# Recommender tower with looked-up and gathered embeddings: the spread row indices go through SBUF, the vectors get a third PSUM bank, the weights are staged in another order

## The chip, the core and the metric

The kernel runs on one core of one Trainium2 chip. The metric is device microseconds (us) of one execution of the program. Of the profile's engines PE is TensorE (PEld its weight loads), DVE is VectorE, ACT is ScalarE, POOL is GpSimd and SP is SyncE.

## The reference

For a batch of 2048 the reference takes one 128-wide row from each of 26 embedding tables and a dense vector of 128, forms all products of pairs among these 27 vectors, and sends the products with the dense vector (once ahead of them, once behind them) through three layers:

```python
e = jnp.stack([tbl_0[ids[:, 0]], ..., tbl_25[ids[:, 25]]], axis=1)     # 2048 x 26 x 128
sd = jnp.einsum('bfd,bd->bf', e, dense)
ss = jnp.einsum('bfd,bgd->bfg', e, e)
z = jnp.concatenate([dense, sd, ss[:, iu, ju]], axis=1)                # iu, ju: i < j
h = jnp.concatenate([z, dense], axis=1)                                # 607 wide
h = jnp.maximum(h @ W_top1 + b_top1, 0.0)                              # 512
h = jnp.maximum(h @ W_top2 + b_top2, 0.0)                              # 256
y = h @ W_top3                                                         # 1
```

Ten tables have 1000 rows each; the others have 1250 to 125000. All is float32.

## The kernel before, in words

The batch is cut into 8 tiles of 256 samples. Every engine's instructions stand in an order written out by hand and wait on semaphores with constant values; nothing is scheduled by a planner. Engines take their instructions strictly in this order.

**Looked-up tables.** The ten small tables stay in SBUF, each as a rounded part `table_hi` and a rest `table_lo`, of 8 chunks of 128 rows. They are read two at a time, so a tile has five pairs (`LB = 5`). For a pair, PE spreads the pair's 2 x 256 indices over all 128 partitions with two matmuls of a one-column selector (`spread`, line 335, into a PSUM tile `ps_i`, of which there are two). DVE then compares them eight times, once for each chunk, with the row numbers of the chunk (`make_onehot`, line 629: 128x512, the row number is a scalar read from SBUF for each partition), and PE multiplies 32 times with the chunks of the tables (`look_up`, lines 351 and 353). The compares come in four units of two, and `onehot` is a ring of four units: it holds just the eight compares of one pair.

**Gathered tables.** POOL fetches rows of the other sixteen tables by indirect DMA, 16 for each half of a tile (`u` = 0, 1), 32 to a tile (line 312). PE transposes them in four blocks of four to a half (`turn`, line 367). A block's rows can be overwritten when it has been transposed.

**Vectors.** Looked-up and transposed blocks go to PSUM tiles `ps_v` (two banks in turn) and from there to the SBUF tile `vectors`. ACT copies the five looked-up blocks and each half's blocks 0 and 2 (line 512), DVE copies blocks 1 and 3 (line 639).

**Products and layers.** `multiply` (line 387) makes all products in four parts of 128 small matmuls. They are copied out (lines 519, 646), sent to HBM (line 225) and read back regrouped by nine DMAs on SP's queue (line 229). The layers of tile t - 1 (lines 397 to 435, PSUM `ps_h`) are computed between the parts of tile t. Activations are split in a rounded and a rest part by ACT and DVE (lines 523 to 540, 658 to 679).

**Staging.** The ten tables, then W_top1's dense rows, then W_top2 are loaded in turn to three staging places. ACT rounds each (`round_item`, line 549) and DVE subtracts (`split_item`, line 685), which frees the place. W_top1's pair rows come last (nine DMAs, line 281). A tile's PE order is: five lookups, transposes of half 0, product part 0, layer 1 (first half), part 1, layer 1 (second half), transposes of half 1, part 2, layer 2, part 3, layer 3. Tile 0 has no layers, and its half 0 is transposed after the third lookup.

## Time and profile before

| | us |
|---|---|
| runs | 475.7, 471.78, 475.15 |
| median | 475.15 |
| profiled execution, its own time | 472.69 |
| its span in the profile | 470.9 |

| engine | busy us | share of the span |
|---|---|---|
| PE | 373.0 | 79% |
| PEld | 328.3 | 70% |
| DVE | 290.1 | 62% |
| POOL | 252.1 | 54% |
| ACT | 115.0 | 24% |

The granted TensorE clock is 0.937 of full speed over the span. The profiled execution's own time is 1.8 us more than its span. Matmuls are pipelined, so a busy PE is not a PE at its peak: the distance from one start to the next tells more than the busy time. All times in rows count from the span's start.

### The profile page before, as it was taken

The numbers are of one execution on the slowest core, as the hardware profiler recorded it, in microseconds if no ns is written. First come the engines' busy times: TensorE is split into PE (matmuls) and PEld (weight loads), VectorE is DVE, ScalarE is ACT, GpSimd is POOL, SyncE is SP. The second block draws the span as 40 slices with busy tenths as digits, with TensorE's granted clock in tenths as the row PEclk, the third lists the DMA queues.
The fourth block names the chain that finished last, engine by engine and source line by source line (L and its number), as shares of the span: only waits on it lengthen the run. The fifth ranks groups of instructions, "written<-read, shape, count | busy, mean of one in ns | idle before, by whom it ended". The sixth has DMA issues, their size and how long they took to land.

```text
span 470.9 us, 14003 instructions
## 1 busy us (share of the span) xinstructions
PE 373.0 (79%) x6304; PEld 328.3 (70%) x6304; DVE 290.1 (62%) x457; ACT 115.0 (24%) x214; POOL 252.1 (54%) x260
## 2 busy tenths in 40 slices
PE   0685761598889986998889888998899788997827
PEld 0674650586879775896779777986788677976726
DVE  3795712896729844396739854894469562973312
ACT  4223111112421142112421133114211331113403
POOL 5777777400777347760777357754776277710000
PEclk9987995699989989799999999999999998999959
DMA  6644325300225111330225112511243022400030
GB/s 215 216 147 134 91 61 149 112 0 1 59 55 165 29 37 52 123 96 0 60 53 162 33 44 59 161 46 34 53 139 81 17 57 62 154 17 4 3 109 1
DMA packets 19599, 36.42 MB, mean 77 GB/s; under 512 B 7036, under 2 KB 12884, under 8 KB 19540
## 3 DMA queue, kind: packets, MB, share of 16 engines
q0 software_dynamic: 8192, 16.79, 13.6%
q1 hardware_dynamic: 9428, 18.21, 11.7%
q8 instruction: 50, 0.82, 0.7%
q10 hardware_dynamic: 1920, 0.52, 0.5%
q14 instruction: 9, 0.07, 0.0%
HBM read 28.42 MB, written 7.09 MB: 75 GB/s over the span
## 4 chain that ended last, share of the span: by engine, by line
DVE 45%; PE 37%; issue 7%; ACT 5%; DMA 4%; SPq 1%; ACTq 1%; DVEq 0%
DVE onehot L629 39%; PE ps_g L387 11%; PE ps_h L397 6%; PE ps_v L367 5%; PE ps_h L398 5%; DVE vectors L639 3%; PE ps_v L351 2%; ACT vectors L512 2%; PE ps_h L415 2%; PE ps_h L429 2%; DMA staging<-in_small_tables 2%; DVE table_lo L685 1%; PE ps_v L353 1%; PE ps_i L335 1%; DMA staging<-in_w_pairs 1%
## 5 line engine op out<-in xcount | busy, mean ns | idle before, releaser
L312 POOL DMA_INDIRECT rows<-in_tbl,idx x256 | 251.9, 984 | 161.7 <-PE ps_v L367 84.2
L629 DVE TENSOR_SCALAR onehot<-ps_i,rown_sb 128x512 fp32r<-128x512 f32 x320 | 213.9, 743 | 11.7 <-PE ps_v L353 6.5
L351 PE MATMUL ps_v<-onehot,table_hi 128*128 128x256 f32 x640 | 172.1, 304 | 25.4 <-DVE onehot L629 21.5
L353 PE MATMUL ps_v<-onehot,table_lo 128*128 128x256 f32 x640 | 161.7, 287 | 0.0
L351 PEld LDWEIGHTS ps_v<-onehot,table_hi 128*128 128x128 f32 x640 | 124.7, 195 | 41.8 <-issue 23.8
L353 PEld LDWEIGHTS ps_v<-onehot,table_lo 128*128 128x128 f32 x640 | 125.0, 195 | 0.0
L512 ACT COPY vectors<-ps_v 128x512 f32<-128x512 f32 x72 | 44.9, 625 | 201.5 <-PE ps_v L353 177.3
L387 PE MATMUL ps_g<-vectors 128*32 128x27 f32 x4096 | 54.2, 197 | 24.5 <-DVE vectors L639 12.5
L387 PEld LDWEIGHTS ps_g<-vectors 128*32 128x32 f32 x4096 | 46.4, 114 | 34.6 <-issue 31.0
L639 DVE COPY vectors<-ps_v 128x512 f32<-128x512 f32 x32 | 22.1, 690 | 44.2 <-PE ps_v L367 44.2
L367 PE MATMUL ps_v<-eye_sb,rows 128*128 128x128 f32 x256 | 38.6, 290 | 12.0 <-ACT vectors L512 10.8
L367 PEld LDWEIGHTS ps_v<-eye_sb,rows 128*128 128x128 f32 x256 | 29.3, 147 | 19.0 <-issue 17.4
L335 PE MATMUL ps_i<-ids_row,pick 10*128 10x256 f32 x80 | 20.9, 342 | 21.8 <-ACT ids_row L556 13.0
L335 PEld LDWEIGHTS ps_i<-ids_row,pick 10*128 10x128 f32 x80 | 12.5, 194 | 29.6 <-issue 9.9
L397 PE MATMUL ps_h<-pairs_hi,w_hi 128*128 128x256 f32 x96 | 24.9, 288 | 8.2 <-ACT pairs_hi L527 8.2
L668 DVE TENSOR_TENSOR r_lo<-work,r_hi 128x256 fp32r<-128x256 f32 x32 | 13.5, 422 | 22.9 <-ACT r_hi L537 22.6
L676 DVE TENSOR_SCALAR work<-work,w_sb 128x256 f32<-128x256 f32 x8 | 3.3, 408 | 37.8 <-ACT work L540 37.8
L646 DVE COPY work<-ps_g 128x432 f32<-128x432 f32 x16 | 9.7, 608 | 26.5 <-PE ps_g L387 26.5
L536 ACT ACTIVATE work<-ps_h,b_sb 128x256 f32<-128x256 f32 x32 | 15.2, 475 | 41.5 <-PE ps_h L415 41.5
L398 PE MATMUL ps_h<-pairs_hi,w_lo 128*128 128x256 f32 x96 | 24.7, 286 | 0.1
L397 PEld LDWEIGHTS ps_h<-pairs_hi,w_hi 128*128 128x128 f32 x96 | 18.7, 195 | 8.4 <-ACT pairs_hi L527 8.4
L397 PE MATMUL ps_h<-r_hi,w_hi 128*128 128x256 f32 x64 | 19.8, 332 | 0.2 <-ACT r_hi L537 0.2
(46 smaller groups left out, 267.9 us busy)
## 6 DMA issues: line engine op xcount, KB each, us to landing
grams_out<-work SPq DMA_DIRECT2D x8, 864.0 KB, 3.8
rows<-in_tbl,idx POOLq DMA_INDIRECT x256, 2.5
staging<-in_small_tables SPq DMA_DIRECT2D x7, 512.0 KB, 3.9
work<-in_small_tables SPq DMA_DIRECT2D x3, 512.0 KB, 5.4
x<-in_dense SPq DMA_DIRECT2D x6, 128.0 KB, 2.8
work<-grams_out SPq DMA_DIRECT2D x8, 78.0 KB
work<-grams_out SPq DMA_DIRECT2D x8, 72.0 KB
staging<-in_w_dense SPq DMA_DIRECT2D x1, 512.0 KB, 5.1
```

Of the source, the lines that this page charges most:

```text
L312: nc.gpsimd.indirect_dma_start(rows[u][:, v, :], None, tables[f], bass.IndirectOffsetOnAxis(ap=idx[:, t, u, f:f + 1], axis=0),).then_inc(r ...
L335: last = nc.tensor.matmul(ps_i[pair % 2][:, h, :], pick[:, l:l + 1].to_broadcast([NL, P]), ids_row[:, tile[1] % 2, :], start=True, stop=True)
L351: nc.tensor.matmul(to, table_hi[:, l, chunk, :], a, start=chunk == 0 and h == 0, stop=False, skip_group_check=True)
L353: last = nc.tensor.matmul(to, table_lo[:, l, chunk, :], a, start=False, stop=chunk == CHUNKS - 1, skip_group_check=True)
L367: last = nc.tensor.transpose(ps_v[bank][:, n * P:(n + 1) * P], rows[u][:, v, :], eye_sb[:])
L387: last = nc.tensor.matmul(ps_g[k % GRAM_BANKS][c * COLUMNS:(c + 1) * COLUMNS, q, 0:VECTORS], vectors[:, first:first + 2 * COLUMNS - 1:2], ...
L397: nc.tensor.matmul(to, w_hi, a_hi, start=first, stop=False)
L398: nc.tensor.matmul(to, w_lo, a_hi, start=False, stop=False)
L512: nc.scalar.copy(to, frm).then_inc(vectors_out[bank], 1)
L536: nc.scalar.activation(r1[:, step % 2, :], frm, ACT.Relu, bias=bias)
L629: last = nc.vector.tensor_scalar(onehot[:, unit % RING, c, :, :], ps_i[pair % 2][:], rown_sb[:, chunk:chunk + 1], None, ALU.is_equal)
L639: nc.vector.tensor_copy(to, frm).then_inc(vectors_out[bank], 1)
```

## The change

**Spread indices.** ACT copies the spread indices from PSUM to a new SBUF tile `spread` (one, not two), and DVE compares from there. `ps_i` becomes one tile. The copy of a pair waits until all compares of the pair before it are made; the next pair's spread matmuls wait for the copy. `ids_row` has one place in place of two, and the next tile's indices are rounded just before the copy of the last looked-up block instead of behind it.

**Banks.** `ps_v` has three banks, numbered through all tiles. The PSUM bank comes from `ps_i`.

**Staging.** W_top2 comes ahead of W_top1's dense rows, which now stage in `work`. The pair rows of W_top1 are rounded and split within tile 1, behind its lookups, no longer ahead of tile 1. ACT issues only two DMAs before it rounds the first indices, the others later.

**Order on DVE and ACT.** In tile 0, DVE makes pair 3's compares before it copies half 0's blocks. In later tiles, the eight compares of the next tile's first pair stand together behind product part 1's copy and ahead of the last two splits of layer 1, no longer two by two between the splits. PE's order by stage stays. The last tile's nine regrouping DMAs are issued five on SP and four on ACT. The product copies wait for the sending to HBM instead of the reading back. `y` lies in `r2`.

```diff
-        ps_v = [psum(f"ps_v{b}", [P, 512]) for b in range(2)]
-        ps_i = [psum(f"ps_i{b}", [P, 2, TILE]) for b in range(2)]
+        ps_v = [psum(f"ps_v{b}", [P, 512]) for b in range(V_BANKS)]        # V_BANKS = 3
+        ps_i = psum("ps_i", [P, 2, TILE])
+        spread = sb("spread", [P, 2, TILE], F32)
...
# tensor
+            def spread_ids(t, pair):
+                before = unit_number(t, pair)                               # t * LB + pair
+                if pair == 0:
+                    pe.wait_ge(looked_rounded, t + 1)
+                if before > 0:
+                    pe.wait_ge(spread_out, before)
...
# scalar
+            def take_spread(t, pair):
+                before = unit_number(t, pair)
+                act.wait_ge(ids_spread, before + 1)
+                if before > 0:
+                    act.wait_ge(onehot_made, before * UNITS)
+                nc.scalar.copy(spread[:], ps_i[:]).then_inc(spread_out, 1)
...
             for t in range(1, tiles):
                 for pair in range(LB):
+                    if pair + 1 < LB:
+                        take_spread(t, pair + 1)
+                    elif t + 1 < tiles:
+                        round_looked(t + 1)
                     block_out(t, pair)
+                if t == 1:
+                    act.wait_ge(w1_in, 16 * len(ROWS))
+                    nc.scalar.copy(w1_hi[:], w1_raw).then_inc(hi_made, 1)
+                    act.wait_ge(small_in, 48)
                 if t + 1 < tiles:
-                    round_looked(t + 1)
+                    take_spread(t + 1, 0)
...
# vector
             def make_onehot(t, pair, n):
                 if n == 0:
-                    dve.wait_ge(ids_spread, t * LB + pair + 1)
+                    dve.wait_ge(spread_out, unit_number(t, pair) + 1)
...
-                    last = nc.vector.tensor_scalar(onehot[:, unit % RING, c, :, :], ps_i[pair % 2][:],
+                    last = nc.vector.tensor_scalar(onehot[:, unit % RING, c, :, :], spread[:],
                                                    rown_sb[:, chunk:chunk + 1], None, ALU.is_equal)
...
-                for m in range(M1):
-                    if t + 1 < tiles:
-                        make_onehot(t + 1, 0, m)
-                    split_r1(t - 1, m)
-                    if m == 1:
-                        gram_out(t, 1)
+                split_r1(t - 1, 0)
+                split_r1(t - 1, 1)
+                gram_out(t, 1)
+                if t + 1 < tiles:
+                    make_onehots(t + 1, 0)
+                split_r1(t - 1, 2)
+                split_r1(t - 1, 3)
...
# end of the last tile: sync, scalar
-            regroup(sp, tiles - 1)
+            regroup_back(sp, t, range(0, len(ROWS), 2))
+            regroup_back(act, t, range(1, len(ROWS), 2))
```

**DVE, tile 0 from pair 3's compares to tile 1's start.** `onehot` rows are the compares (eight to a pair), `vectors` rows copy blocks of half 0 or 1, `w_lo` 128x1024 is W_top2's split and `w_lo` 128x1536 that of W_top1's pair rows. Before:

```order
L685 TENSOR_TENSOR table_lo<-staging,table_hi 128x1024 x2
L639 COPY vectors<-ps_v 128x4x4x16x2 x2
L629 TENSOR_SCALAR onehot<-ps_i,rown_sb 128x512 x8
L685 TENSOR_TENSOR table_lo<-work,table_hi 128x1024
L685 TENSOR_TENSOR table_lo<-staging,table_hi 128x1024
L629 TENSOR_SCALAR onehot<-ps_i,rown_sb 128x512 x8
L654 COPY vectors<-x 128x128x2
L646 COPY work<-ps_g 128x27x16
L639 COPY vectors<-ps_v 128x4x4x16x2 x2
L646 COPY work<-ps_g 128x27x16
L719 TENSOR_TENSOR staging<-staging 128x512
L685 TENSOR_TENSOR wd_lo<-staging,wd_hi 128x512
```

Now, from behind pair 3's compares:

```order
L659 COPY vectors<-ps_v 128x4x4x16x2 x2
L706 TENSOR_TENSOR table_lo<-work,table_hi 128x1024
L706 TENSOR_TENSOR table_lo<-staging,table_hi 128x1024
L645 TENSOR_SCALAR onehot<-spread,rown_sb 128x512 x8
L674 COPY vectors<-x 128x128x2
L735 TENSOR_TENSOR work<-work 128x512
L706 TENSOR_TENSOR w_lo<-staging,w_hi 128x1024
L706 TENSOR_TENSOR wd_lo<-work,wd_hi 128x512
L645 TENSOR_SCALAR onehot<-spread,rown_sb 128x512 x8
L666 COPY work<-ps_g 128x27x16
L659 COPY vectors<-ps_v 128x4x4x16x2 x2
L666 COPY work<-ps_g 128x27x16
```

The copies of half 0's blocks moved behind pair 3's compares; the second row of eight compares in the list now belongs to tile 1 and stands before tile 0's last product copies.

**ACT, the end of tile 1's lookups.** `vectors<-ps_v 128x2x128x2` copies a looked-up block, `128x4x4x16x2` a transposed one. Before:

```order
L588 CAST w_hi<-staging 128x1536
L512 COPY vectors<-ps_v 128x2x128x2 x5
L556 CAST ids_row<-ids_raw 10x256
L512 COPY vectors<-ps_v 128x4x4x16x2 x2
L523 CAST x_hi<-x 128x256
```

Now:

```order
L559 COPY spread<-ps_i 128x512
L504 COPY vectors<-ps_v 128x2x128x2
L552 CAST ids_row<-ids_raw 10x256
L504 COPY vectors<-ps_v 128x2x128x2
L606 CAST w_hi<-staging 128x1536
L559 COPY spread<-ps_i 128x512
L504 COPY vectors<-ps_v 128x4x4x16x2 x2
L515 CAST x_hi<-x 128x256
```

A copy of spread indices stands ahead of each block's copy, the index rounding is before the last looked-up block, and W_top1's rounding is inside the tile.

## Rows read from the trace of the kernel before

**Rows 1.** The page: busy time by engine, and the chain that ended last by engine.

```profile
PE 373.0 (79%) x6304; PEld 328.3 (70%) x6304; DVE 290.1 (62%) x457; ACT 115.0 (24%) x214; POOL 252.1 (54%) x260
...
DVE 45%; PE 37%; issue 7%; ACT 5%; DMA 4%; SPq 1%; ACTq 1%; DVEq 0%
```

**Rows 2.** Groups by form: count | busy us, mean ns | idle before, releasers.

```profile
L629 DVE TENSOR_SCALAR onehot<-ps_i,rown_sb 128x512 fp32r<-128x512 f32 x320 | 213.9, 743 | 11.7 <-PE ps_v L353 6.5 <-PE ps_i L335 5.1
...
L512 ACT COPY vectors<-ps_v 128x512 f32<-128x512 f32 x72 | 44.9, 625 | 201.5 <-PE ps_v L353 177.3 <-PE ps_v L367 24.2
...
L668 DVE TENSOR_TENSOR r_lo<-work,r_hi 128x256 fp32r<-128x256 f32 x32 | 13.5, 422 | 22.9 <-ACT r_hi L537 22.6 <-issue 0.3
...
L685 DVE TENSOR_TENSOR table_lo<-staging,table_hi 128x1024 fp32r<-128x1024 f32 x7 | 8.4, 1217 | 2.7 <-ACT table_hi L549 2.7
```

**Rows 3.** Windows, tile 3: length, busy by engine, granted clock, DMA share, GB/s.

```profile
195.67:245.65 49.98, 44.63 (x789) 39.12 (x789) 33.97 (x56) 12.60 (x25) 27.94 (x29) 1.00 0.24 68
```

**Rows 4.** Timeline, tile 3's lookups: start us, us, what, count [idle before <-releaser].

```profile
195.67 0.49 PE L335 MATMUL ps_i<-ids_row,pick 10*128 10x256 f32 x2
200.12 0.50 PE L335 MATMUL ps_i<-ids_row,pick 10*128 10x256 f32 x2
...
197.42 21.16 DVE L629 TENSOR_SCALAR onehot<-ps_i,rown_sb 128x512 fp32r<-128x512 f32 x32 [1.27 <-PE ps_v L353]
```

**Rows 5.** Source lines of DVE's two SBUF-only forms: ns min/median/max.

```profile
L676 DVE TENSOR_SCALAR work<-work,w_sb x8: 352/354/592, 137.3 to 466.3; 128x256 f32<-128x256 f32 x8
...
L654 DVE COPY vectors<-x x8: 284/285/329, 55.1 to 398.3; 128x256 f32<-128x256 f32 x8
```

**Rows 6.** Timeline, one gather (POOL) and the DVE instruction that overlaps it.

```profile
341.41 0.94 POOL L312 DMA_INDIRECT rows<-in_tbl,idx  x1 [0.30 <-issue]
...
341.92 0.55 DVE L676 TENSOR_SCALAR work<-work,w_sb 128x256 f32<-128x256 f32 x1 [4.68 <-ACT work L540]
```

**Rows 7.** Timeline of PE, tile 3: transposes and product parts of both halves.

```profile
220.84 0.49 PE L335 MATMUL ps_i<-ids_row,pick 10*128 10x256 f32 x2 [0.99 <-ACT ids_row L556]
...
222.71 1.14 PE L367 MATMUL ps_v<-eye_sb,rows 128*128 128x128 f32 x8 [0.36 <-ACT vectors L512]
224.69 1.53 PE L387 MATMUL ps_g<-vectors 128*32 128x27 f32 x128 [0.83 <-DVE vectors L639]
...
236.58 1.40 PE L367 MATMUL ps_v<-eye_sb,rows 128*128 128x128 f32 x8 [0.66 <-ACT vectors L512]
238.81 1.61 PE L387 MATMUL ps_g<-vectors 128*32 128x27 f32 x128 [0.83 <-DVE vectors L639]
```

**Rows 8.** Timeline, start and tile 0: ACT, DVE and POOL.

```profile
5.16 1.28 ACT L556 ACT_TABLE_LOAD   x1 [5.16 <-issue]
...
7.90 5.36 DVE L629 TENSOR_SCALAR onehot<-ps_i,rown_sb 128x512 fp32r<-128x512 f32 x8 [5.14 <-PE ps_i L335]
...
41.70 0.69 DVE L639 COPY vectors<-ps_v 128x512 f32<-128x512 f32 x1 [4.35 <-PE ps_v L367]
...
49.84 5.35 DVE L629 TENSOR_SCALAR onehot<-ps_i,rown_sb 128x512 fp32r<-128x512 f32 x8
...
45.57 0.94 POOL L312 DMA_INDIRECT rows<-in_tbl,idx  x1 [0.30 <-issue]
```

**Rows 9.** Timeline, from tile 0 to tile 1: PE, DVE, ACT and SP's queue.

```profile
71.11 0.79 PE L335 MATMUL ps_i<-ids_row,pick 10*128 10x256 f32 x2
87.42 0.55 PE L351 MATMUL ps_v<-onehot,table_hi 128*128 128x256 f32 x1 [15.52 <-DVE onehot L629]
...
84.20 1.76 DVE L685 TENSOR_TENSOR w_lo<-staging,w_hi 128x1536 fp32r<-128x1536 f32 x1 [8.77 <-ACT w_hi L588]
...
82.70 1.47 ACT L588 CAST w_hi<-staging 128x1536 fp32r<-128x1536 f32 x1 [8.53 <-DMA staging<-in_w_pairs]
...
73.97 3.14 SPq L281 DMA_DIRECT2D staging<-in_w_pairs  x9
```

**Rows 10.** Timeline, behind the last tile: the nine regrouping DMAs.

```profile
450.88 3.15 SPq L229 DMA_DIRECT2D work<-grams_out  x9
```

More of the change, by code:

```diff
@@ L66 @@
 STEPS = M1 + M2 + 1
-FIRST_TILE = (0, 0)
-FREE = 1
-SPREAD_AFTER = [0, -UNITS] + [(pair - 1) * UNITS for pair in range(2, LB)]
 def gathers(g):
@@ L356, in look_up @@
                         last.then_inc(onehot_used, 1)
-                last.then_inc(turned[bank], 1)
-            def turn(tile, u):
-                for g in range(GB):
-                    b = turned_block(u, g)
-                    bank = bank_of(tile, b)
-                    each = 16 * len(gathers(g))
-                    pe.wait_ge(rows_in[u][g], times(tile, each, each))
-                    bank_free(tile, b)
-                    for n, v in enumerate(gathers(g)):
-                        last = nc.tensor.transpose(ps_v[bank][:, n * P:(n + 1) * P], rows[u][:, v, :], eye_sb[:])
-                    last.then_inc(turned[bank], 1)
@@ new lines, in look_up, with turn @@
+                if pair == LB - 1 and t + 1 < tiles:
+                    spread_ids(t + 1, 0)
+            def turn(t, u, some):
+                for g in some:
+                    number = number_of(t, turned_block(u, g))
+                    pe.wait_ge(rows_in[u][g], (t + 1) * 16 * len(gathers(g)))
+                    bank_free(number)
+                    for n, v in enumerate(gathers(g)):
+                        last = nc.tensor.transpose(ps_v[number % V_BANKS][:, n * P:(n + 1) * P], rows[u][:, v, :],
+                                                   eye_sb[:])
+                    last.then_inc(turned[number % V_BANKS], 1)
@@ new lines, in layer2 @@
+            def layer2(t, m):
+                c = slice(m * P, m * P + P)
+                to, done = step_free(t, M1 + m)
+                for k in range(M1):
+                    if m == 0:
+                        number = step_number(t, k)
+                        pe.wait_ge(layer_read[number % 2], number // 2 + 1)
+                    with_high(to, w2_hi[:, k, c], w2_lo[:, k, c], r1_hi[:, k, :], first=k == 0)
+                if m == 0:
+                    pe.wait_ge(r1_split, t * M1 + M1)
+                for k in range(M1):
+                    last = nc.tensor.matmul(to, w2_hi[:, k, c], r1_lo[:, k, :], start=False, stop=k == M1 - 1)
+                last.then_inc(done, 1)
@@ L446, in _, with layer3 @@
+            def layer3(t):
+                to, done = step_free(t, M1 + M2)
+                pe.wait_ge(r2_weighted, t * M2 + M2)
+                nc.tensor.matmul(to[0:1], ones[:], r2[:, M2 - 1, :], start=True, stop=True).then_inc(done, 1)
             pe.wait_ge(picks_made, 1)
-            spread(FIRST_TILE, 0)
-            lookups(FIRST_TILE, range(0, 3))
+            spread_ids(0, 0)
+            for pair in range(3):
+                look_up(0, pair)
             pe.wait_ge(eye_in, 16)
-            turn(FIRST_TILE, 0)
@@ L480, in by_position @@
+            for m in range(M1):
+                layer1(tiles - 1, m)
+            for m in range(M2):
+                layer2(tiles - 1, m)
+            layer3(tiles - 1)
         def by_position(a):
```

431 lines of the change are left out of this document (207 added, 224 removed).

## The prediction, made before the changed kernel was run

> **What bounds the kernel now.** I read the page first. PE is busy 79% and DVE 62% of the span, but the chain that ended last lies 45% on DVE and 37% on PE [rows 1]: both bound, in different places. The groups say where DVE's part comes from: 320 compares of 743 ns, 213.9 us, nearly never waiting [rows 2]. Then the timeline of one undisturbed tile (tile 3, 49.98 us at full clock [rows 3]). Its lookups run from the spread at 195.67 to the last looked-up matmul at 220.84 - 0.99 = 219.85 [rows 4, 7], 24.2 us. The first pair, whose compares are already made, takes PE 200.12 - 195.67 = 4.45 us [rows 4]; that is PE's own pace. DVE makes the 32 compares of the other four pairs in 21.16 us, 0.66 us from start to start (each overlaps the next by 0.08), 5.3 us a pair [rows 4]. So the lookups end at DVE's pace. Behind them PE waits at a row of small stops: 0.99 for rounded indices, 0.36 and 0.66 for a bank that ACT empties, 0.83 twice for the last block's copy [rows 7]. The one large stop is 15.52 us ahead of tile 1, where W_top1's pair rows are loaded, rounded and split before DVE makes tile 1's first compares [rows 9].
>
> **The compare.** It now reads SBUF and writes SBUF, with its scalar in SBUF. No such instruction of 512 elements is in the trace; these rows bound it. DVE's subtractions with two inputs take 422 ns for 256 elements and 1217 for 1024 [rows 2]: 795 / 768 = 1.04 ns an element and a fixed part of 157. The compare from PSUM fits the same rate: 743 = 157 + 530 + 56 for its scalar. But the copy within SBUF takes 285 for 256 [rows 5] = 157 + 128, half that rate, and the multiply with a scalar from SBUF, the nearest form, takes 354 (median) [rows 5], 69 more. At half the rate the compare costs 354 + 256 x 0.52 = **490**; if it fell back to the full rate for its added elements, 354 + 265 = 620; if the source made no difference, 743; below 354 it can't be. I take 490, since both rows with one SBUF input show the half rate. From start to start that is 490 - 80 = 0.41 us, 3.3 us for a pair's eight instead of 5.36.
>
> **Lookups, tiles 1 to 7.** DVE has to wait for ACT's copy of the next spread, a PSUM read of 128x512 like ACT's 625 ns block copy [rows 2]. One `spread` tile puts it in series: 3.3 + 0.1 (last overlap) + 0.62 + two handovers of about 0.05 = 4.1 us a pair, under PE's 4.45. It sits on the path only where this exceeds PE's pace. So PE's pace holds: 5 x 4.45 = 22.25 instead of 24.2, **-1.9 a tile**. ACT's 40 copies (25 us) fall in its idle time: it is busy 12.60 of 49.98 [rows 3].
>
> **Transposes.** Half 0: the 0.99 wait goes, because the indices are rounded before the last block's copy; the third bank removes the 0.36. The last block still needs block 0's bank, and ACT has the spread copy ahead of it. Walked from the last lookup: block copy until 0.65, spread copy 1.2, block 0's copy 1.8, PE's block 3 2.4, DVE's copy and start of the product 3.4. Before it was 224.69 - 219.85 = 4.84 [rows 7]: **-1.4**. Half 1: 0.66 goes; DVE's eight compares now stand in one piece before the last two splits, 3.3 us, and just finish when layer 1's last output comes: **-0.7**. Together -4.0 a tile, seven times: **-28**. In tile 1, W_top1's rounding (1.47) and split (1.76) [rows 9] come between lookups and block copies: **+1.3**, partly hidden behind the transposes.
>
> **Start, tile 0 and the step to tile 1.** DVE's compares begin at 7.90 since ACT issues seven DMAs before its table load at 5.16 [rows 8]; with two ahead they begin near 5.7 (-2.2). Five times eight compares take 5 x 2.05 less (-10.3). The wait of 4.35, and another 0.95 like it, for transposed blocks [rows 8] goes, as pair 3's compares stand ahead (-5.3). Tile 0's last compare, 49.84 + 5.35 = 55.2 [rows 8], comes at 37.4; I add 1.6 because the tables arrive at the DMAs' pace: 39. From there, PE took 71.90 - 55.2 = 16.7 to tile 1's spread [rows 8, 9]. This stays, and about 2 are added: half 1's gathers land only 2.5 behind 45.57 + 0.94 [rows 8], at 49, and DVE now has the splits of W_top2 (1.22) and the dense rows, and tile 1's first compares, ahead of the product copy. Tile 1's lookups start at 58 rather than 87.42: **-29.4**. This is the largest term; the 15.52 [rows 9] is half of it.
>
> **End.** The last nine DMAs take SP's queue 3.15 [rows 10], 0.35 each; five take 1.8: **-1.35** of the 8.54 that ACT waits.
>
> **Sum.** 472.7 - 28 + 1.3 - 29.4 - 1.35 = 415. The profiled execution lies 2.5 under the median of the runs; I forecast **417** for the median.
>
> **Gathers.** POOL needs 32 gathers a tile, each 0.94 + 0.30 [rows 6], 40 us. In 50 this has 10 to spare, in 46 only 6. The compares in their new form are the kind of which one was stretched when it met a gather: 0.55 rather than 0.35, while the gather kept its 0.94 [rows 6]; the longest was 592 [rows 5]. Two of eight were stretched by about 0.2. A pair's eight compares would so lose up to 8 x 0.05 = 0.4: 4.5 us, still PE's pace, as the ring gives DVE some 2 us of advance. The Trainium skill ("SBUF — State Buffer", Who interferes with whom) says that GpSimd and a DVE instruction in a two-port mode hold a shared port in turn, the later one fully blocked. The trace agrees in one direction, the stretched multiply; no row shows it for a gather under a train of compares. By that rule each gather that meets compares would wait for one to end, which is the second rival.
>
> **Rivals.**
> 1. *The compare stays at 743.* For it: no 512-element compare from SBUF is in the trace. Against: both one-input SBUF rows. Then the single spread tile costs: 8 x 0.66 + 0.08 + 0.62 + 0.15 = 6.1 a pair, lookups 26.7 (+2.5); half 1 waits for compares in one piece (+1.3), half 0 keeps -1.4. 7 x 2.4 = +17, +1.3, the step to tile 1 only -24, end -1.35: **465**.
> 2. *Gathers become the bound.* If those that meet compares (about 18 of a tile's 32) wait for one each, 0.3 to 0.49, a tile needs 40 + 5 to 9 = 45 to 49. From 46 on PE waits for rows. At 49, with the start 3 later, 415 + 7 x 3 + 3 = **440**.
> 3. *Gathers starve, and the kernel becomes slower.* If a gather gets through only when DVE stops for the spread copy, once a pair, 5 pass in the lookups' 22 us instead of 18, and 13 x 1.25 = 16 us are missing: 56 a tile. 415 + 7 x 10 = **485**. It decides from a mean above 1.7 us for each gather from start to start (54 us a tile). Against: gathers under single SBUF copies kept 0.94.
> 4. *The start shrinks less*, because the tables' loads, 5 MB, compete with the gathers and set tile 0: 15 of the 29 remain, **430**.
>
> **Chances.** Forecast 0.62 (own range 404 to 430, from 4 us for the starting phase, 1 us a tile for half-clock stretches and compares between 0.38 and 0.46); rival 1 0.10, rival 2 0.15, rival 3 0.04, rival 4 0.09. The range 404 to 450 leaves out rivals 1 and 3, a little of 2, and a few hundredths below. One percent is about what a measurement of this kernel tells from no change. Faster by more: 0.90; within: 0.05; slower: 0.05.
>
> **What would show it.** Compares of about 490 ns; PE's spreads 4.45 us apart through all five pairs; no wait for rounded indices; tile 3 at 46 us; tile 1's first lookup near 58; POOL starting a gather each 1.25 to 1.35 us. Compares above 700, gathers above 1.5 us apart, or PE waiting for `rows` would prove me wrong.

## The result, and the profile after

The changed kernel takes **427.33 us** in the median of four runs (424.27 to 430.71), beside 475.42 (471.78 to 483.11) before. The ratio is 0.899, with a 95% interval of 0.889 to 0.909. I had forecast 417 us, and 404 to 450 as the range. The profiled execution of the changed kernel is the slowest of the four, 430.71 us (its span is 428.9); ratios, differences between runs and the times of the experiments leave such slow executions out, so that the changed kernel counts there with 426.04. Where its tile 0 matters below, a second trace with the same tile 0 (span 423.0, experiment x8_one_queue) stands beside it.

The page of the changed kernel, busy time by engine and the chain that ended last, to be held against [rows 1]:

```profile
PE 358.3 (84%) x6304; PEld 328.4 (77%) x6304; DVE 216.8 (51%) x457; ACT 136.8 (32%) x254; POOL 274.1 (64%) x260
...
PE 68%; POOL 10%; issue 8%; DVE 8%; DMA 3%; ACT 2%; ACTq 0%; SPq 0%; POOLq 0%
```

DVE's part of the chain has gone from 45% to 8%. What took its place is PE, which was wanted, and POOL with 10%, which had no part in the chain before. POOL's busy time has also grown by 22 us, from 252.1, although it does the same 256 gathers. Its group and that of the compares, with count, busy time, mean ns and idle time:

```profile
L312 POOL DMA_INDIRECT rows<-in_tbl,idx x256 | 273.9, 1070 | 102.9 <-issue 76.2
...
L645 DVE TENSOR_SCALAR onehot<-spread,rown_sb 128x512 fp32r<-128x512 f32 x320 | 140.1, 492 | 32.6 <-ACT spread L559 17.7 <-PE ps_v L354 11.3
```

The compare fell from 743 ns [rows 2] to 492, where I had worked out 490. Tile 3, a tile at full clock, as the window of it (length, then busy time of PE, PEld, DVE, ACT, POOL, the granted clock, the DMA share and GB/s), and the same for the whole stretch of tiles 1 to 7, first after and then before:

```profile
169.27:215.24 45.97, 42.87 (x789) 38.96 (x788) 25.31 (x56) 15.36 (x30) 30.42 (x30) 1.00 0.27 76
...
69.80:404.33 334.53, 304.24 (x5513) 279.45 (x5512) 175.17 (x378) 107.53 (x208) 219.81 (x214) 0.97 0.26 74
```

```profile
87.42:446.57 359.15, 319.22 (x5512) 281.29 (x5512) 238.18 (x383) 87.34 (x173) 186.39 (x194) 0.97 0.22 62
```

PE now works 42.87 of 45.97 us; before it was 44.63 of 49.98 [rows 3]. The seven tiles gave 24.6 us.

The timeline of the changed kernel's tile 3 (start, length, what, count, then the idle time before it and what ended it), PE and DVE:

```profile
169.27 0.50 PE L332 MATMUL ps_i<-ids_row,pick 10*128 10x256 f32 x2
173.72 0.49 PE L332 MATMUL ps_i<-ids_row,pick 10*128 10x256 f32 x2
...
182.62 0.49 PE L332 MATMUL ps_i<-ids_row,pick 10*128 10x256 f32 x2
...
190.92 0.49 PE L332 MATMUL ps_i<-ids_row,pick 10*128 10x256 f32 x2
194.43 1.75 PE L383 MATMUL ps_g<-vectors 128*32 128x27 f32 x128 [0.98 <-DVE vectors L659]
...
205.11 1.47 PE L368 MATMUL ps_v<-eye_sb,rows 128*128 128x128 f32 x12
206.81 0.63 PE L368 MATMUL ps_v<-eye_sb,rows 128*128 128x128 f32 x4 [0.23 <-ACT vectors L504]
208.27 1.82 PE L383 MATMUL ps_g<-vectors 128*32 128x27 f32 x128 [0.83 <-DVE vectors L659]
```

```profile
171.03 3.79 DVE L645 TENSOR_SCALAR onehot<-spread,rown_sb 128x512 fp32r<-128x512 f32 x8 [1.19 <-PE ps_v L354]
175.53 3.64 DVE L645 TENSOR_SCALAR onehot<-spread,rown_sb 128x512 fp32r<-128x512 f32 x8 [0.71 <-ACT spread L559]
```

PE's spreads stand 4.45 us apart (the one at 190.92 is the next tile's, behind two pairs), and PE never stops in the lookups. DVE waits 0.71 for each copy of the spread indices. That is the series I had feared; it keeps PE's pace, as the trains start 4.4 to 4.5 us apart (175.53 - 171.03 = 4.50). There is no wait for rounded indices, and one bank wait of 0.23 is left ahead of half 1's last block.

**The start is where the gain is missing.** Tile 1's lookups begin at 69.8 (66.5 in the second trace), not at 58. PE waits there for gathered rows, twice; these are the last blocks of half 0 and half 1 of tile 0:

```profile
35.64 1.11 PE L368 MATMUL ps_v<-eye_sb,rows 128*128 128x128 f32 x4 [7.69 <-DMA rows<-in_tbl,idx]
...
61.31 1.12 PE L368 MATMUL ps_v<-eye_sb,rows 128*128 128x128 f32 x4 [6.11 <-DMA rows<-in_tbl,idx]
```

POOL and DVE in the same stretch:

```profile
8.77 3.80 POOL L312 DMA_INDIRECT rows<-in_tbl,idx  x1 [0.30 <-issue]
...
24.36 5.93 POOL L312 DMA_INDIRECT rows<-in_tbl,idx  x1 [0.31 <-issue]
...
55.54 0.94 POOL L312 DMA_INDIRECT rows<-in_tbl,idx  x1 [0.30 <-issue]
```

```profile
24.63 2.36 DVE L706 TENSOR_TENSOR table_lo<-staging,table_hi 128x1024 fp32r<-128x1024 f32 x2
26.91 3.26 DVE L645 TENSOR_SCALAR onehot<-spread,rown_sb 128x512 fp32r<-128x512 f32 x8
```

A gather that takes 0.94 alone [rows 6] lasts 5.93 us. It starts just ahead of two splits and ends at 30.29, which is 0.12 behind the last of eight compares (26.91 + 3.26 = 30.17). The windows up to the end of the 32nd gather give POOL's busy time in gathers (then the clock, the DMA share and GB/s), before and after:

```profile
0.00:46.52 46.52, 34.05 (x32) 0.89 0.58 180
```

```profile
0.00:56.49 56.49, 44.10 (x32) 0.91 0.57 168
```

Tile 0's 32 gathers cost POOL 10.05 us more, and the last one ends 9.97 later. POOL had next to no idle time but the 0.30 between gathers, so nothing absorbed it. The last gather, issued at 55.54, also landed late: its rows were there at 61.30, 5.8 us after, where I had counted 3.4 (0.94 and 2.5 to land). The 2.5 in the profile of the kernel before runs from the issue, so I had counted the 0.94 twice, and the row should have been there after 2.5. W_top1's nine loads had been issued from 51.32 on.

### The profile page after: what moved, and what is told of

It is laid out like the page before. It is cut to its first block, busy times and chain, and to the rows that moved or that the text cites. A ratio compares the mean times of both kernels' runs of the same rounds, so it can differ in the third digit from the quotient of the medians.

```text
span 428.9 us, 14089 instructions
## 1 busy us (share of the span) xinstructions
PE 358.3 (84%) x6304; PEld 328.4 (77%) x6304; DVE 216.8 (51%) x457; ACT 136.8 (32%) x254; POOL 274.1 (64%) x260
## 3 DMA queue, kind: packets, MB, share of 16 engines
q0 software_dynamic: 8192, 16.79, 15.5%
## 4 chain that ended last, share of the span: by engine, by line
PE 68%; POOL 10%; issue 8%; DVE 8%; DMA 3%; ACT 2%; ACTq 0%; SPq 0%; POOLq 0%
PE ps_v L352 17%; PE ps_v L354 16%; PE ps_g L383 12%; POOL rows L312 10%; PE ps_h L395 6%; PE ps_h L396 5%; DVE onehot L645 4%; PE ps_v L368 3%; PE ps_i L332 3%; DVE vectors L659 3%; PE ps_h L426 2%; PE ps_h L412 2%; DMA rows<-in_tbl,idx 1%; PE ps_h L432 1%; DMA grams_out<-work 1%
## 5 line engine op out<-in xcount | busy, mean ns | idle before, releaser
L312 POOL DMA_INDIRECT rows<-in_tbl,idx x256 | 273.9, 1070 | 102.9 <-issue 76.2
L352 PE MATMUL ps_v<-onehot,table_hi 128*128 128x256 f32 x640 | 164.3, 295 | 0.0
L645 DVE TENSOR_SCALAR onehot<-spread,rown_sb 128x512 fp32r<-128x512 f32 x320 | 140.1, 492 | 32.6 <-ACT spread L559 17.7
L383 PE MATMUL ps_g<-vectors 128*32 128x27 f32 x4096 | 55.8, 200 | 29.7 <-issue 14.2
L383 PEld LDWEIGHTS ps_g<-vectors 128*32 128x32 f32 x4096 | 47.8, 116 | 40.3 <-issue 36.8
L368 PE MATMUL ps_v<-eye_sb,rows 128*128 128x128 f32 x256 | 34.9, 281 | 16.7 <-DMA rows<-in_tbl,idx 13.8
L368 PEld LDWEIGHTS ps_v<-eye_sb,rows 128*128 128x128 f32 x256 | 28.3, 143 | 20.9 <-DMA rows<-in_tbl,idx 14.4
L395 PE MATMUL ps_h<-pairs_hi,w_hi 128*128 128x256 f32 x96 | 26.3, 299 | 7.6 <-ACT pairs_hi L519 7.6
L559 ACT COPY spread<-ps_i 128x512 f32<-128x512 f32 x40 | 23.3, 583 | 18.9 <-PE ps_i L332 10.8
L396 PE MATMUL ps_h<-pairs_hi,w_lo 128*128 128x256 f32 x96 | 26.1, 297 | 0.0
L511 ACT COPY work<-ps_g 128x432 f32<-128x432 f32 x16 | 8.3, 519 | 50.3 <-PE ps_g L383 40.7
```

The lines of the kernel that those rows point to most:

```text
L312: nc.gpsimd.indirect_dma_start(rows[u][:, v, :], None, tables[f], bass.IndirectOffsetOnAxis(ap=idx[:, t, u, f:f + 1], axis=0),).then_inc(r ...
L352: nc.tensor.matmul(to, table_hi[:, l, chunk, :], a, start=chunk == 0 and h == 0, stop=False, skip_group_check=True)
L368: last = nc.tensor.transpose(ps_v[number % V_BANKS][:, n * P:(n + 1) * P], rows[u][:, v, :], eye_sb[:])
L383: last = nc.tensor.matmul(ps_g[k % GRAM_BANKS][c * COLUMNS:(c + 1) * COLUMNS, q, 0:VECTORS], vectors[:, first:first + 2 * COLUMNS - 1:2], ...
L395: nc.tensor.matmul(to, w_hi, a_hi, start=first, stop=False)
L396: nc.tensor.matmul(to, w_lo, a_hi, start=False, stop=False)
```

## The experiments

**x1_port: gathers alone against trains of one kind.** A kernel of its own: eight gathers a phase, and beside them in turn nothing, a train of compares from PSUM, one of compares from SBUF, one of subtractions of two 128x1024 inputs, a mix as in tile 0, loads of 512 KB, and loads with an SBUF train. It computes nothing of the reference.

```diff
+            for phase in range(PHASES):
+                if phase == 1:
+                    compares(16, ps_i)
+                if phase in (2, 6):
+                    compares(26, spread)
+                if phase == 3:
+                    subtracts(9)
+                if phase == 4:
+                    for _ in range(2):
+                        subtracts(2)
+                        compares(8, spread)
+                # phases 5 and 6: four loads of 512 KB on SP
```

> A kernel of its own, not the tower: POOL fetches eight times 128 rows in each of seven phases while DVE and SP do one thing each: (0) nothing, (1) 16 compares from PSUM back to back, (2) 26 compares from SBUF back to back, (3) 9 subtractions of 128x1024 with two SBUF inputs, (4) twice: two such subtractions and eight compares from SBUF, (5) SP loads 4 x 512 KB with DVE idle, (6) SP loads 4 x 512 KB under 26 compares from SBUF. The output is zeros. Theory A (DVE's SBUF instructions hold what a gather needs): gathers take 0.94 us in phases 0, 1 and 5; in phase 2 one gather lasts until the train of compares ends (up to 10 us), in phase 3 and 4 gathers of 2 to 6 us. Theory B (the table loads hold the gathers up): phases 2 and 3 stay at 0.94 us, phase 5 and 6 show gathers of 2 us and more.

POOL's and DVE's timeline of it: one gather and the train that it ran under, for compares from PSUM, compares from SBUF, subtractions, the mix, the loads alone (a gather without a train), and compares from SBUF with loads.

```profile
21.46 10.63 DVE L87 TENSOR_SCALAR onehot<-ps_i,rown_sb 128x512 fp32r<-128x512 f32 x16 [12.54 <-DMA rows<-in_tbl,idx]
25.39 0.94 POOL L72 DMA_INDIRECT rows<-in_tbl,idx  x1 [0.30 <-issue]
...
33.02 10.38 DVE L87 TENSOR_SCALAR onehot<-spread,rown_sb 128x512 fp32r<-128x512 f32 x26 [0.93 <-DMA rows<-in_tbl,idx]
36.30 1.28 POOL L72 DMA_INDIRECT rows<-in_tbl,idx  x1 [0.30 <-issue]
...
46.75 10.30 DVE L96 TENSOR_TENSOR rest<-high,low 128x1024 fp32r<-128x1024 f32 x9 [3.35 <-DMA rows<-in_tbl,idx]
49.09 1.97 POOL L72 DMA_INDIRECT rows<-in_tbl,idx  x1 [0.30 <-issue]
...
69.05 3.55 POOL L72 DMA_INDIRECT rows<-in_tbl,idx  x1 [0.30 <-issue]
69.34 2.35 DVE L96 TENSOR_TENSOR rest<-high,low 128x1024 fp32r<-128x1024 f32 x2
...
80.81 0.94 POOL L72 DMA_INDIRECT rows<-in_tbl,idx  x1 [0.31 <-issue]
...
91.00 10.38 DVE L87 TENSOR_SCALAR onehot<-spread,rown_sb 128x512 fp32r<-128x512 f32 x26 [16.15 <-DMA rows<-in_tbl,idx]
94.29 7.22 POOL L72 DMA_INDIRECT rows<-in_tbl,idx  x1 [0.30 <-issue]
```

Under compares from PSUM a gather keeps its 0.94, and under loads alone too. Under compares from SBUF each takes 1.28, so the train as such doesn't shut it out. Under long subtractions with two SBUF inputs it takes 1.97. In the mix, one that starts ahead of the subtractions takes 3.55. With loads beside the SBUF train, one of the three gathers that met it took 7.22 us, up to 0.13 behind the end of the train (101.51 against 101.38). DVE was never slowed: 26 compares took 10.38 us in either phase, 0.40 a piece, whether or not loads ran. So the gather is the one that pays here, and how much depends on what else runs. The loads of the last phase had landed by 99.68, when SP sent the output behind its wait for them; the gather of 7.22 us ended 1.8 us after that, so its end followed the train's. Neither theory of the expectation came true as it stood: no gather lasted to the end of the train without loads, and the loads alone delayed none. The Trainium skill ("SBUF — State Buffer", Who interferes with whom) says that whoever issues first holds the shared ports for the whole instruction while the other fully blocks. The 1.28 agree with that: 0.34 more than alone, and the compares follow each other at 0.40. The Trainium skill ("SBUF — State Buffer", A bandwidth-pool intuition that's wrong) puts the end of such a block at about 115 ns behind DVE's end. The two long cases agree (0.12 and 0.13), though they ran to the end of a whole train and not of one instruction. The Trainium skill ("SBUF — State Buffer", Who interferes with whom) also infers that subtractions with two inputs leave the making of a gather's descriptors alone. The 1.97 does not decide that, as each gather here also reads its row numbers (`idx`) from SBUF, and no run separates the two.

**x2_psum_compare: the staging and the order alone.** Compares read PSUM again, with two `ps_i` and therefore two vector banks.

```diff
-V_BANKS = 3
+V_BANKS = 2
-                    last = nc.vector.tensor_scalar(onehot[:, unit % RING, c, :, :], spread[:],
+                    last = nc.vector.tensor_scalar(onehot[:, unit % RING, c, :, :], ps_i[unit_number(t, pair) % 2][:],
```

> The changed kernel with its staging and orders, but with the compares from PSUM again: two ps_i, two vector banks, no copy to SBUF. Theory A: tile 0's gathers are as before (half 0 done by 24 us rather than 34), compares 743 ns, lookups at 5.3 us a pair again; tile 1 starts near 63 us, tiles as before or 0.5 us longer: about 450 us in all. Theory B: the gathers of tile 0 stay as late as in the changed kernel, tile 1 starts at 70 or later: 458 us. If nearly all the gain were from the staging: 430.

Measured: 466.98 us, ratio to the kernel before 0.987 (0.978 to 0.996). Its window up to the 32nd gather, and its waits (us in total, times, longest):

```profile
0.00:47.94 47.94, 35.56 (x32) 0.89 0.62 186
```

```profile
PE ps_v L368 <- DVE vectors L655: 19.9, 10, 2.7
...
PE ps_v L368 <- ACT vectors L504: 11.6, 17, 2.9
```

Tile 1's lookups start at 67.9, so the staging gives 19.5 us at the start without the new compare. But a mean tile is 1.9 us longer than before (53.2 against 51.3): eight compares of 742 ns in one piece hold up DVE's block copies, and PE waits for these (19.9 us in all, 0.5 before). The SBUF compare with its third bank is then worth 40.9 us (466.98 - 426.04), and all of it lies behind the start: tile 1 began at 69.8 and 66.5 with SBUF compares, and at 67.9 without. The gathers need 35.6, 1.5 more than before. The run lies 17 above theory A's 450, mostly because the tiles grew by 1.9 us and not by 0.5, and because tile 1 starts 5 later than it said.

**x3_two_banks: the third bank taken back.**

```diff
-V_BANKS = 3
+V_BANKS = 2
```

> The changed kernel with two vector banks instead of three. My theory: each half's transposes wait for a bank again (0.36 and 0.66 us a tile) and the last copy comes later: 0.9 to 1.4 us a tile, 7 to 10 us in all, 434 to 437 us. Rival (the ACT and DVE copies behind the transposes set the time anyway): within 2 us of the changed kernel.

Measured: 432.62 us, ratio 0.913 (0.904 to 0.922), 6.6 above the changed kernel. The two intervals overlap, but its executions begin at 430.42, and those of the changed kernel that count end at 428.61. The theory had 7 to 10 us, the rival under 2. The bank waits are back in its tile 3:

```profile
196.79 1.14 PE L368 MATMUL ps_v<-eye_sb,rows 128*128 128x128 f32 x8 [0.36 <-ACT vectors L504]
...
211.28 0.63 PE L368 MATMUL ps_v<-eye_sb,rows 128*128 128x128 f32 x4 [0.67 <-ACT vectors L504]
```

**x4_tile0_psum: tile 0's compares from PSUM, all others from SBUF.**

```diff
-                    last = nc.vector.tensor_scalar(onehot[:, unit % RING, c, :, :], spread[:],
+                    last = nc.vector.tensor_scalar(onehot[:, unit % RING, c, :, :], (spread if t else ps_i)[:],
```

> The changed kernel, but in tile 0 alone the compares read the spread indices from PSUM; the next spread then waits for the compares. Theory A: no gather of tile 0 is held up by a train of compares; half 0's gathers end by 27 us rather than 34, half 1's by 48 rather than 56, tile 1 starts near 62 rather than 69.8: 418 to 422 us, although DVE has 10 us more to do in tile 0. Theory B: gathers as late as in the changed kernel, tile 1 at 70 or later: 427 to 432 us.

Measured: 423.35 us, ratio 0.895 (0.886 to 0.903); tile 1 starts at 67.6.

```profile
0.00:47.61 47.61, 35.24 (x32) 0.86 0.61 186
```

This one edit takes 8.9 of the 10.05 us off the gathers and both waits for rows off PE. It shows that the SBUF compares of tile 0 cost the gathers that time. (The second wait has a further reason to go: W_top1's loads are issued at 55.31 in this run, 8 us after the last gather was done.) Yet tile 1 begins only 2.2 earlier than in the profiled execution, and 1.1 later than in the second trace: DVE's compares are now 2.05 us longer a pair, and PE waits for them. The interval of the ratio overlaps with that of the changed kernel.

**x5_w1_later: W_top1's loads held back.**

```diff
             sp.wait_ge(lo_made, W2 + 1)
+            sp.wait_ge(products, 3)
             for n, r in enumerate(ROWS):
```

> The changed kernel, with the nine loads of W_top1's pair rows held back until tile 0's third product part is made, so that they no longer run beside the last gathers of tile 0. In the changed kernel half 1's last gather was issued at 55.5 us and its rows came at 61.3, 5.8 us later, while the nine loads had been issued near 51.5. Theory L (the loads delay the landing of these rows): the rows come at 58 to 59, PE's 6.1 us wait for them shrinks to 3 or 4, tile 1's lookups start at 66.5 to 67.5 instead of 69.8, and the run is 2 to 3 us faster than the changed kernel, near 425. Rival (the landing is late for another reason, or what follows it is bound by DVE's and ACT's work for W_top2 and the dense rows): tile 1 still starts at 69 to 70 and the time stays at 427 within 1.5; if W_top1's pair rows then come too late for tile 1's layer, ACT waits behind tile 1's lookups and the time rises to 429 to 432.

Measured: 423.66 us, ratio 0.894 (0.886 to 0.902). PE at half 1's last block in it, and in x8_one_queue, where the loads come early:

```profile
55.96 0.65 PE L369 MATMUL ps_v<-eye_sb,rows 128*128 128x128 f32 x4 [1.42 <-DMA rows<-in_tbl,idx]
```

```profile
58.09 1.12 PE L368 MATMUL ps_v<-eye_sb,rows 128*128 128x128 f32 x4 [4.82 <-DMA rows<-in_tbl,idx]
```

The last gather starts at 53.40 here and at 52.29 there, and the rows come 2.6 and 5.8 us after. So the loads beside it cost 3.2 us of landing. It is the same in every trace in which PE waits for these rows: 5.0 to 6.2 in the five with the loads early, 2.5 to 2.6 in the four with them late. Tile 1 starts at 64.4. In the time of the whole kernel this is 2.4 us less than the changed kernel's, and the intervals overlap.

**x6_w1_early: W_top1's rounding and split back ahead of tile 1.**

```diff
             gram_out(0, 3)
+            split_item(W1, w1_lo[:], w1_raw, w1_hi[:])
+            dve.wait_ge(small_in, 48)
+            make_onehots(1, 0)
...
-                if t == 1:
-                    split_item(W1, w1_lo[:], w1_raw, w1_hi[:])
-                    dve.wait_ge(small_in, 48)
```

> The changed kernel, with the rounding and splitting of W_top1's pair rows and tile 1's first compares back ahead of tile 1, in the order of the kernel before; everything else as changed. Theory S (this move alone takes away the large stop ahead of tile 1): the stop comes back, 8 to 12 us ahead of tile 1's first looked-up matmul, tile 1's lookups start at 78 to 82 instead of 69.8, tiles 2 to 7 are unchanged, and the run takes 435 to 439. Rival (the rest of tile 0 sets the start, so that the loads have landed by then and the move is worth little): the start comes 2 to 4 us later, and the run takes 429 to 431.

Measured: 426.0 us, ratio 0.897 (0.890 to 0.904). My theory fell: undoing this move costs nothing. The stop ahead of tile 1 in it, and the issue of the loads:

```profile
67.66 0.55 PE L352 MATMUL ps_v<-onehot,table_hi 128*128 128x256 f32 x1 [2.58 <-DVE onehot L644]
```

```profile
46.77 4.29 SPq L283 DMA_DIRECT2D staging<-in_w_pairs  x9
```

The loads go out at 46.77, against 73.97 before [rows 9], because W_top2's split frees their place early. By the end of tile 0 they have long landed, and nothing has to wait for them.

**x9_w2_late and x10_w1_both_back: the other half, and both.** x9 moves W_top2's and the dense rows' rounding and splits behind tile 0's last product part, so the loads go out late, but W_top1 is still split inside tile 1. x10 does this and x6's edit.

```diff
-            split_item(W2, w2_lo[:].rearrange("p k n -> p (k n)"), staged[W2 % STAGES],
-                       w2_hi[:].rearrange("p k n -> p (k n)"))
-            split_item(WD, wd_lo[:], wd_raw[:, 0:UPPER1], wd_hi[:])
             make_onehots(1, 0)
             gram_out(0, 1)
             block_out(0, turned_block(1, 1))
             block_out(0, turned_block(1, 3))
             gram_out(0, 3)
+            split_item(W2, w2_lo[:].rearrange("p k n -> p (k n)"), staged[W2 % STAGES],
+                       w2_hi[:].rearrange("p k n -> p (k n)"))
+            split_item(WD, wd_lo[:], wd_raw[:, 0:UPPER1], wd_hi[:])
```

> The changed kernel, with W_top2's and the dense rows' rounding and splitting behind tile 0's last product part, where they stood before; so W_top1's nine loads are issued near 68 us instead of 48 to 51. Their rounding stays inside tile 1, behind its lookups. Theory E (the large stop before the change came from loads issued late AND used ahead of tile 1; either half of the change alone takes it away): no stop comes back. The loads land near 77, ahead of the end of tile 1's lookups near 88, tile 1's lookups start at 64 to 66, as in the run with the loads delayed, and the run takes 422 to 426. Rival (only early loads take the stop away): ACT waits in tile 1 for the loads behind its lookups, 5 us or more, and the run takes 430 or more.

> The changed kernel, with both parts of the staging order undone: W_top2's and the dense rows' splits behind tile 0's last product part, and W_top1's rounding and split and tile 1's first compares ahead of tile 1. Theory E (each part alone suffices, both undone bring the stop back): PE waits 13 to 16 us ahead of tile 1's first looked-up matmul, as before (15.52 there), tile 1's lookups start at 78 to 81, and the run takes 437 to 441, 12 to 14 above the run with one part undone. Rival (the order of staging is worth little beside the faster compares): the stop is under 6 us and the run stays below 432.

Measured: x9 419.92 us, ratio 0.885 (0.879 to 0.891); x10 432.7, ratio 0.914 (0.907 to 0.920). PE in x9 and in x10:

```profile
55.06 0.66 PE L368 MATMUL ps_v<-eye_sb,rows 128*128 128x128 f32 x4 [1.84 <-DMA rows<-in_tbl,idx]
```

```profile
76.89 0.55 PE L352 MATMUL ps_v<-onehot,table_hi 128*128 128x256 f32 x1 [14.02 <-DVE onehot L644]
```

And ACT in x10, then in x9, at W_top1's rounding:

```profile
72.69 1.47 ACT L598 CAST w_hi<-staging 128x1536 fp32r<-128x1536 f32 x1 [8.64 <-DMA staging<-in_w_pairs]
```

```profile
87.54 1.46 ACT L606 CAST w_hi<-staging 128x1536 fp32r<-128x1536 f32 x1
```

With both undone the stop is back, 14.02 us (15.52 before), and ACT waits 8.64 for the loads as it did then (8.53). With one undone there is no such stop. The four medians:

| | split inside tile 1 | split ahead of tile 1 |
|---|---|---|
| loads early | 426.04 (the changed kernel) | 426.0 (x6) |
| loads late | 419.92 (x9) | 432.7 (x10) |

Either half alone removes the stop, so the second adds nothing to that. What the early loads do add is a cost: rows that land 3.2 us later, and two more splits beside the last gathers. x9 starts tile 1 at 63.2 and has, with x11, the lowest time. Its interval of the ratio just overlaps with that of the changed kernel (up to 0.891, from 0.889), and lies under that of x8_one_queue (from 0.894), whose start is the changed kernel's. So a gain of 6 us is likely and not shown beyond doubt. My expectation had the mechanism; x10's time lies 4 below it, because its tile 1 starts at 76.9, not 78 to 81, and its tile 1 isn't lengthened by W_top1's split (48.4 against 51.4 in x9).

**x7_pauses: pauses in tile 0's trains.**

```diff
-                    last = nc.vector.tensor_scalar(onehot[:, unit % RING, c, :, :], spread[:],
+                    last = nc.vector.tensor_scalar(onehot[:, unit % RING, c, :, :], (ps_i if t == 0 and n == 0 else spread)[:],
```

> The changed kernel, with the first two of each pair's eight compares reading the indices from PSUM in tile 0 alone, so that the train of two-port compares there has a pause of about 1.5 us in each pair. Theory P (gathers of tile 0 are starved by long unbroken trains of two-port instructions while loads run): the gather of 5.93 us becomes 3 or less, half 0's last gather ends 2 to 4 us earlier than 34.0, PE's wait of 7.7 us for half 0's rows shrinks by as much, tile 1 starts at 67 to 68.5 and the run takes 423 to 426. Rival (the order and landing of the loads set tile 0): the gathers move, tile 1's start does not, and the run takes 427 or, by 40 more compares' worth of 0.25 us less what is hidden, up to 429.

Measured: 423.86 us, ratio 0.892 (0.886 to 0.899). The time is in the first theory's range, but the trace doesn't bear it out.

```profile
0.00:54.74 54.74, 42.39 (x32) 0.94 0.59 174
```

The gathers still need 42.4 us: the one of 5.93 has become four of 2.7. Half 0's last gather ends at 32.9, 1.1 earlier and not 2 to 4. PE waits 5.28 and 6.11 for rows. Tile 1 starts at 67.2, which is in the first theory's range too, but no better than the 66.5 of the second trace, whose tile 0 has no pauses. It is settled neither way whether these help; the start of the unchanged tile 0 itself moves by 3 us between two executions.

**x8_one_queue: the last nine DMAs all on SP.** Its tile 0 is that of the changed kernel.

```diff
-            regroup_back(sp, t, range(0, len(ROWS), 2))
+            regroup_back(sp, t, range(len(ROWS)))
-            regroup_back(act, t, range(1, len(ROWS), 2))
```

> The changed kernel, with all nine regrouping DMAs of the last tile on SP's queue, as in the kernel before. By my prediction's term the split over two queues is worth 1.35 us, so the run would take 428.7. The rival, by the two traces: the landing of the last DMA came 4.8 us behind the first issue before and 4.4 us after, so only 0.4 to 0.5 us are gained by the split, as the transfers and not the issues set most of it: the run takes 427.8, which cannot be told from the changed kernel, and its trace shows nine issues in 3.1 us and a DMA wait of 8.4 to 8.5 instead of 7.9.

Measured: 427.66 us, ratio 0.901 (0.894 to 0.909), not to be told from the changed kernel. The end of the changed kernel, with both queues, and then of this one:

```profile
408.56 1.66 SPq L239 DMA_DIRECT2D work<-grams_out  x5
408.56 1.75 ACTq L239 DMA_DIRECT2D work<-grams_out  x4
412.92 0.83 ACT L519 CAST pairs_hi<-work 128x768 fp32r<-128x768 f32 x1 [7.91 <-DMA work<-grams_out]
```

```profile
402.74 3.15 SPq L239 DMA_DIRECT2D work<-grams_out  x9
407.98 0.83 ACT L519 CAST pairs_hi<-work 128x768 fp32r<-128x768 f32 x1 [8.79 <-DMA work<-grams_out]
```

From first issue to the rounding it is 4.36 us on two queues and 5.24 on one (4.90 before). The issues got 1.4 shorter, the landing 0.5 to 0.9.

The window up to the 32nd gather is the second measurement of that tile 0, with the long gather at 3.55 instead of 5.93:

```profile
0.00:53.24 53.24, 40.63 (x32) 0.91 0.60 178
```

**x11_later_pauses: x5 and x7 together.** The diff is theirs.

> The changed kernel with two edits together: W_top1's loads held back until tile 0's third product part is made, and the first two of each pair's eight compares of tile 0 reading PSUM. If the two act on different waits (half 1's landing, half 0's starved gathers) their gains add: tile 1's lookups start at 61 to 63, the run takes 419 to 422. If half 0's delay only moves into half 1's (POOL's total of gathers sets tile 0), tile 1 starts at 64 to 65 and the run takes 423 to 424, as with the first edit alone.

Measured: 419.74 us, ratio 0.888 (0.881 to 0.895). The time would suit the sum of two gains, but tile 1 starts at 66.0, later than in x5 alone (64.4), and the gathers need 43.7 us. The start does not show the pauses adding anything. The intervals of this run and x5 overlap.

**x12_w2_late_mix: x9, and tile 0's first three pairs from PSUM.**

```diff
-                    last = nc.vector.tensor_scalar(onehot[:, unit % RING, c, :, :], spread[:],
+                    last = nc.vector.tensor_scalar(onehot[:, unit % RING, c, :, :], (spread if unit_number(t, pair) > 2 else ps_i)[:],
```

> The changed kernel with W_top2's and the dense rows' splits behind tile 0's last product part (as in the run with them late), and tile 0's first three pairs compared from PSUM; pairs 3 and 4 and all later tiles compare from SBUF. In tile 0 the first 32 gathers took POOL 44.1 us in the changed kernel, 41.0 with the splits late, 35.2 with all of tile 0's compares from PSUM. Theory G (gathers held up under tile 0's SBUF compares while tables load are what PE waits for): their sum falls to 36 to 38 us, the 32nd ends at 48 to 50 instead of 53.5, both waits for rows (5.2 and 1.8 us) go, tile 1's lookups start at 60.5 to 62.5 instead of 63.2, and the run takes 417 to 419. Rival (DVE is the next bound of tile 0: three pairs' compares cost it 3 x 2.05 = 6 us more, just as much as PE waited for rows): the gathers get faster all the same, but PE waits for compares instead, tile 1 starts at 63 to 65, and the run takes 420 to 422.

Measured: 424.14 us, ratio 0.894 (0.890 to 0.899).

```profile
0.00:50.27 50.27, 37.89 (x32) 0.93 0.59 177
```

The rival held in the trace, though the time lies 2 above its range. The gathers fell to 37.9 and end 3.2 earlier than in x9, both waits for rows are gone, and PE waits for compares and block copies instead; tile 1 starts at 63.3, as in x9 (63.2). POOL and DVE bound tile 0 at nearly the same time, so easing one at the cost of the other gives nothing. The median is 4 us above that of x9, but the intervals of the two ratios overlap (0.890 to 0.899 and 0.879 to 0.891), and the two profiled executions are only 1.5 us apart. Of these, tiles 1 and 2, 1.8 us longer together, hold all. What lengthens them stays open.

## Why the prediction was right and where it was not

**Right: the compare, the lookups, the transposes.** The compare's 490 by bounds from two other forms was measured at 492. Lookups in tile 3 take 21.7 us (169.27 to 190.99), 2.5 less than before where I had 1.9. PE's pace of 4.45 holds, but it includes the spread for the next pair, and the last pair's is made behind the lookups: they take 4 x 4.45 and 3.9, not 5 x 4.45. From the last lookup to the product it is 3.5 us for half 0 (forecast 3.4), and 3.2 for half 1 (205.11, where the transposes start, to 208.27; before, 234.88 to 238.81, so 0.8 less, forecast 0.7). Tile 3 is 45.97, forecast 46. Part of that closeness is luck: these three pieces give 4.6 us and not the 4.0 forecast, and the product parts and layers between them, which I had left as they were, take 0.6 longer (10.7 from half 0's product to half 1's transposes, 10.2 before; 7.0 behind half 1, 6.8 before). Why they do stays open. x3 shows the bank's share, 6.6 us of the whole.

**Nearly: seven tiles.** -26.7 was forecast, -24.6 measured. Tiles 2, 4 and 6 are longer than tile 3 by 2.5 to 3.6: each has one more stop of 2.2 to 2.6 within a product part and a stretch at half clock behind it. PE's row in tile 2:

```profile
162.24 0.41 PE L383 MATMUL ps_g<-vectors 128*32 128x27 f32 x25 [2.56 <-issue]
```

I had allowed for stretches at half clock in the range, not in the sum. The kernel before had long tiles too (its mean is 51.3, its tile 3 49.98), so tile 3 was too good a measure for all seven.

**Wrong: the start, -29.4 forecast, -17.6 measured** (-20.9 in the second trace). This term holds 11.8 of the 15.5 us by which the sum was off (57.5 forecast in all, 42.0 measured from span to span). Two steps of it failed, and each is about half. First, I let tile 0's last compare come at 39; it came at 45.05 (41.8 in x8's trace), since PE had stood 7.69 us for half 0's last rows. Second, from there to tile 1 I counted 18.7; it took 24.7 in both traces, with 6.11 (4.82) of waiting for half 1's last rows. Behind both stand the gathers: I left them at 45.57 + 0.94 for the last one, as before, and priced contention only in the steady tiles. There the rival was worked out with care and did no harm: gathers of tile 3 and later have a mean of 1.03 us, and PE waits for none. The price was right as well: 0.3 to 0.49 for a gather that meets compares, 0.34 in x1. In tile 0 POOL has no slack at all, and the splits and loads come on top. x4 shows the cause of POOL's delay: compares from PSUM give 8.9 of 10.05 us back. x5 shows that of the late landing: the loads, 3.2 us. So the -10.3 that I counted for tile 0's faster compares was worth next to nothing: tile 1 starts at 67.9 and 67.6 where they read PSUM (x2, x4), and at 66.5 to 69.8 where they read SBUF.

My fourth rival had named the place, tile 0, and its 430 lies nearer to the measured 427 than my 417 does; the whole stayed in my range because that was wide enough for it. That rival blamed the tables' loads for slowing gathers; by x1 loads alone leave a gather at 0.94, though the longest gathers were all seen with loads and trains together. The cause was the second rival's, in another place.

**Wrong in its reason: the step to tile 1.** I took the move of W_top1's split for the removal of the 15.52 us stop, and counted +1.3 for its work in tile 1. The loads' early issue does as much. The move alone is worth 12.8 us when the loads come late (x10 against x9) and nothing when they come early (x6). I had read the stop as the work ahead of tile 1, while [rows 9] had it as a wait of 8.53 for the loads.

**Mis-sized: the end.** -1.35 was forecast; the landing came 0.54 earlier than before the change (4.36 against 4.90). I had priced the issues, 0.35 each, but the wait ends with the transfers. The layer behind it took 0.9 us longer in the profiled execution, with more of it at half clock (413.80 to 422.59 at a mean granted clock of 0.71, against 456.67 to 464.59 at 0.80), which took it back.

## What to carry to other kernels

When an instruction gets faster by reading SBUF on DVE, look for GpSimd work beside it, and look first where GpSimd has no slack: the start, not the steady state. Undo each half of a reordering alone and both together; two changes that remove the same stop look like a sum from either side, and the surplus one may cost something. A stop in front of a stage is a wait for something: price the change against what ended the wait (here loads), not against the work behind it.

## What the runs showed of the hardware that I had not expected

- A gather on POOL took 0.94 us alone, under compares from PSUM, and under loads alone; 1.28 under back-to-back compares within SBUF; 1.97 under subtractions of two 128x1024 SBUF inputs; 3.55 where it met a change from subtractions to compares, without loads; and 7.22, up to the end of the train, with loads. In x1 DVE lost nothing, 0.40 us a compare throughout.
- In tile 0 the same lengths come back from trace to trace: 3.80 under three splits in a row (8.77 in the changed kernel, and in x3, x8, x9 and x10), 5.93 at one place (also in x9 and x10), 3.55 at that place in x3, x5, x6 and x8. With tile 0's compares from PSUM a gather under the splits still took 3.5 (x2, x4), and in the kernel before 2.2. From tile 1 on, where no table is loaded, none took more than 2.2 in the changed kernel. Whether the loads are needed for the longest cases is not settled.
- The same tile 0 gave starts of tile 1 at 69.8 and 66.5 in two executions, with the long gather at 5.93 in one and 3.55 in the other. The time of such a stage is no single number.
- The rows of a gather landed 2.5 to 2.6 us after the issue without other loads, and 5.0 to 6.2 with nine loads issued shortly before.
